# A new order of VectorE's work in each slot of the first stage of a graph kernel

**Profiler page.** How to read it: one execution, slowest core, us unless ns; L and a number is a source line. 1 busy time by engine, 2 the same in 40 slices (tenths; PEclk the granted TensorE clock), 3 DMA queues, 4 the chain that set the end, 5 groups by cost and what they waited for, 6 DMA issues and landing times. The chain is left out here.

```text
span 3537.9 us, 56214 instructions
## 1 busy us (share of the span) xinstructions
PE 3382.1 (96%) x14230; PEld 2619.8 (74%) x14230; DVE 2839.0 (80%) x4921; ACT 2338.5 (66%) x14070; POOL 1810.3 (51%) x2379
## 2 busy tenths in 40 slices
PE   7999998999998999999999999999999999689999
PEld 5666665666565788878788888888888888578888
DVE  5565555655544899999999999999999999568897
ACT  1111111211122799989999999999999999688997
POOL 3212111211112565766656666566666665678886
PEclk9999999999999999999999999999999999899999
DMA  7766566666658767567665676657756656587775
GB/s 266 282 230 230 209 232 243 242 214 231 247 186 226 188 157 176 126 145 173 158 151 131 158 181 161 160 134 163 181 134 167 139 133 169 172 306 248 253 257 198
DMA packets 345402, 685.80 MB, mean 194 GB/s; under 512 B 38990, under 2 KB 252856, under 8 KB 323512
## 3 DMA queue, kind: packets, MB, share of 16 engines
q1 hardware_dynamic: 289088, 594.50, 58.1%
q0 software_dynamic: 21504, 53.31, 4.8%
q10 hardware_dynamic: 34480, 34.34, 2.9%
HBM read 444.01 MB, written 256.18 MB: 198 GB/s over the span
## 5 line engine op out<-in xcount | busy, mean ns | idle before, releaser
L1233 ACT ACTIVATE junk<-psum_a 128x128 f32<-128x128 f32 x6144 | 1606.7, 292 | 200.7 <-PE psum_a L1137 134.3
L1233 ACT ACTIVATION_READ_ACCUMULATOR junk<-psum_a 128x1 f32 x6144 | 1365.6, 223 | 0.0
L1178 DVE TENSOR_REDUCE group_sum<-psum_d 128x56 f32<-128x896 f32 x1024 | 1111.3, 1085 | 85.5 <-PE psum_d L1137 46.0
L1137 PE MATMUL psum_d<-v_t,pk 128*128 128x512 f32 x1920 | 754.2, 393 | 0.0
L1285 POOL DMA_INDIRECT sum_dram<-total,idx_all x512 | 505.9, 988 | 228.2 <-POOL total L1296 124.1
L989 POOL TENSOR_TENSOR own<-whole 128x256 f32<-128x256 f32 x128 | 113.0, 883 | 867.2 <-DVE own_mixed L787 533.6
L745 ACT COPY whole<-ring 128x256 f32<-128x256 f32 x128 | 47.6, 372 | 721.7 <-PE ring L660 721.7
L1136 PE MATMUL psum_d<-u_t,pk 128*128 128x512 f32 x1280 | 504.5, 394 | 6.8 <-issue 5.7
L688 PE MATMUL wide<-shared,h 128*128 128x512 f32 x1024 | 493.8, 596 | 0.0
L1137 PE MATMUL psum_a<-v_t,pk 128*128 128x512 f32 x1152 | 453.7, 394 | 0.0
L1597 ACT ACTIVATE masked<-masked,of_u,half_sign 128x128 f32<-128x128 f32 x1024 | 399.8, 481 | 61.6 <-POOL masked L1534 61.6
(11 more groups left out here) (225 smaller groups left out, 5576.9 us busy)
## 6 DMA issues: line engine op xcount, KB each, us to landing
rows_dram<-split SPq DMA_DIRECT2D x128, 512.0 KB, 3.2
sum_dram<-zero SPq DMA_DIRECT2D x128, 512.0 KB, 4.0
u_t<-rows_dram SPq DMA_DIRECT2D x64, 1024.0 KB
shared<-sum_dram SPq DMA_DIRECT2D x64, 1024.0 KB, 5.7
first_u<-rows_dram SPq DMA_DIRECT2D x62, 1024.0 KB
pk<-pick_dram SPq DMA_DIRECT2D x448, 128.0 KB, 2.7
whole_dram<-whole SPq DMA_DIRECT2D x128, 256.0 KB, 3.4
pick_dram<-first_v SPq DMA_DIRECT2D x128, 256.0 KB, 3.4
```

The lines of the kernel that those rows point to most:

```text
L1137: return nc.tensor.matmul(dst, pk[n % PKS][:, SLOTS + at:SLOTS + at + P], part(v_t[n % VG][:], b, LB), start=False, stop=True)
L1178: nc.vector.tensor_reduce(out_[:, :, 1:EG], in_[:, :, GW:LATE].rearrange("p b (g k) -> p b g k", k=GW), AX, ALU.add, apply_absolute_value= ...
L1233: last = nc.scalar.activation(junk[:, a % RING_A, k * LATE:(k + 1) * LATE], psum_a[a % RING_A][:, k * LATE:(k + 1) * LATE], ACT.Abs, accum ...
```

**Timings so far.**

| | before |
|---|---|
| time, median of 3 | 3538.75 us (3537.7 to 3539.83) |
| profiled execution, its time | 3539.98 us |
| its span | 3537.9 us |
| PE busy in the span | 3382.1 us (96%) |
| DVE busy in the span | 2839.0 us (80%) |
| PE / DVE busy, 600 to 1000 us | 372.07 / 229.95 us |
| mean granted TensorE clock of the run | 0.987 |

**Reference program.**

```python
pre_u = einsum('bud,dk->buk', h, W1[:d])
pre_v = einsum('bvd,dk->bvk', h, W1[d:])
hidden = relu(pre_u[:, :, None, :] + pre_v[:, None, :, :] + b1)
S = sigmoid(einsum('buvk,ko->buvo', hidden, W2)[..., 0] + b2[0])
a_t = einsum('buv,bud->bvd', S * A_a, h)
m_t = einsum('uv,bud->bvd', A_m, h) * h
z_t = beta1 * h + beta2 * (einsum('bvd,de->bve', a_t, Wa) + ba) + beta3 * (einsum('bvd,de->bve', m_t, Wm) + bm)
```

**Patch.** In each slot the order on VectorE was: drain, low halves, own sums, both pairs' picks. It becomes: drain, first pair's picks, low halves, second pair's picks, own sums. The first step of the first pair (`start_pick`) stands ahead of the drain's wait. No other engine's program is changed.

```diff
                         for s in range(NT):
+                            def start(q):
+                                if 0 <= q < len(pairs):
+                                    start_pick(pairs[q])
+
+                            def end(q):
+                                if 1 <= q <= len(pairs):
+                                    pick_v(pairs[q - 1])
+                                if 0 <= q < len(pairs):
+                                    if pairs[q] == PAIRS // 2 + 3:
+                                        take_acc(PAIRS // 2 - 1)
+                                    pick_u(pairs[q])
+
                             g = b * NT + s
+                            start(2 * s - 1)
                             dve.wait_ge(ring_full[1], USES * b + s + 1)
                             waits(dve, rows_stored[g % RW], 32 * (g // RW))
                             waits(dve, slot_free, g - RW + 1)
                             TT(whole[:, g % RW, 1, :], ring[:, BANK:BANK + CW], b1_all[:], ALU.add).then_inc(ring_free[1], 1)
+                            end(2 * s - 1)
                             if s >= 1:
                                 low(b, s - 1)
+                            start(2 * s)
+                            end(2 * s)
                             if s >= 2:
                                 take_own(b, s - 2)
-                            for q in (2 * s - 1, 2 * s):
-                                if 0 <= q < len(pairs):
-                                    p_ = pairs[q]
-                                    start_pick(p_)
-                                    if q:
-                                        pick_v(p_ - 1)
-                                    if p_ == PAIRS // 2 + 3:
-                                        take_acc(PAIRS // 2 - 1)
-                                    pick_u(p_)
-                                elif q == len(pairs) and q:
-                                    pick_v(pairs[q - 1])
```

**Outcome.** The edit cost 1.3% of the run time.

| | before | after |
|---|---|---|
| time, median | 3539.29 us (4 runs, 3537.7 to 3540.75) | 3583.9 us (4 runs, 3582.97 to 3585.04) |
| ratio | | 1.0126, 95% interval 1.0109 to 1.0144 |
| start of the last `mT x Wm` group, end of the first stage | 1108.64 us | 1150.58 us |

A forecast was written before the change was run, and what follows sets the result against it. TensorE sets the first stage's pace, waiting for VectorE's picks, which wait for stores. Loop growth of 4.5 us a batch less 1.1 returned nets 3.4, 44 us over 13 batches, taken as 40: 3578 us, range 3552 to 3602.

The forecast's parts named there:

- What binds: First stage, 150 to 1000 us: TensorE waits 59.1 us for VectorE's pick, VectorE 122.7 us for old picks' stores.
- The 4.7 us from the end of the low halves to the second pair stay: VectorE's slot loop: row and pick stores issue after the low halves; the 4.7 us until the second pair stay unchanged.
- The loop grows by 1.5 us in each of three slots: First pair and own sums leave the store's shadow: about 1.5 us per binding slot, three a batch, 4.5 us.
- About 1.1 us come back in the last such slot: First pair's rank product no longer behind low halves and own sums: about 1.1 us back once; net 3.4 a batch.
- Batches with less other work have slack, so I take 40 us: Over the 13 batches with picks: slack in those with less other work lowers the added 44 us to 40 us.
- The way to the other side: If stores rarely bind, earlier first picks remove most of TensorE's 59 us waits: about 3495 us; faster by over 0.2%, 0.13.

**Why the prediction was right, and where it was off.**

The prediction gave 3578 us (3552 to 3602) and slower; measured were 3583.9 us, 44.6 us above before. The mechanism was right; two terms of its sum were off and partly made up for each other.

**The main cause.** A pick (the 0/1 matrix of one pair of blocks) lies in one of four buffers. VectorE makes two pairs' picks in a slot. A pick can be started only when the store of the pick four earlier has landed, and SyncE issues that store behind the row stores, which wait for VectorE's low halves. So there is a loop on VectorE: low halves of the rows (`low`), 4.7 us of issue and landing, the slot's second pair, other work, the next drain of PSUM, the next low halves. TensorE then waits for the pick. The old order did the first pair and the own sums (`take_own`) inside the 4.7 us, the new one outside them. That this loop is the cause is shown by two kernels with the new order: with eight pick buffers it took 3445.94 us, and with the pick stores issued ahead of the row stores 3449.52 us. The old order with eight buffers took 3451.67 us. Once the loop is open, the new order costs nothing.

- **What binds.** The prediction said that TensorE stands for VectorE's pick and VectorE for the store, about three times a batch. Right: both waits grew together, from 59.1 to 90.5 us and from 122.7 to 168.2 us, in 150 to 1000 us. In the whole stage VectorE waits 38 times in either kernel, 130.8 us before and 183.0 after.
- **The 4.7 us from the end of the low halves to the second pair stay.** Right: 4.68 us before, 4.69 after in the same batch.
- **The loop grows by 1.5 us in each of three slots.** Right: in one batch (batch 10) the time from drain to drain grew by 1.52, 1.87 and 1.48 us, 4.87 in all against the 4.5 expected. Over batches 2 to 14 these three slots grew by 60.9 us, 4.7 a batch (3.3 to 6.4), against 58.5 by the prediction. The two parts of the growth are separable: with the first pair moved alone the kernel took 3562.03 us, with the own sums moved alone 3552.79 us.
- **About 1.1 us come back in the last such slot, as the first pair's rank product no longer stands behind other work; net 3.4 us a batch, 44 us.** Right in total: batches 2 to 14 together, from the second `mT x Wm` group to the fifteenth, went from 912.88 to 955.29 us, 42.4 us or 3.3 a batch, and batch 15, without picks, took 56.05 us in both. The return was sized too small. The slots behind the three became 20.6 us shorter in 13 batches, 1.6 us a batch and not 1.1, and unevenly, by 0.0 to 3.1 us; the first two gaps between drains became 1.9 us longer. In batch 10, whose loop grew by 4.87 us, 2.73 us came back, and the whole batch grew by 2.41 us (74.30 to 76.71). What sets the return of a single batch was not traced.
- **"Batches with less other work have slack, so I take 40 us."** This step failed. Batch 14, which has only eight pairs and none of the other work, grew by 3.3 us, as the mean; the others grew by 2.2 to 5.0 us. The loop binds in every batch with picks: VectorE waits for an old pick's store three times in each of batches 2 to 13 and twice in batch 14, in both kernels. Without the discount the sum would have stood at 44 us, against 42.4 in these batches and 44.6 in all. That it comes this close is in part luck, as the growth and the return were both larger than it had them.
- **The way to the other side, 3495 us by earlier first picks.** It did not come, as the pick's buffer was what bound. Where eight buffers leave the pick's buffer free, the new order took 5.7 us less than the old one (3451.67 to 3445.94), not 59: there the old order keeps only 1.6 us of TensorE's waits for the pick. Of the 5.7 us the first stage shows 3.9 (its last `mT x Wm` group starts at 1013.63 in place of 1017.51 us).
- **What the sum had no term for.** TensorE's clock, and what its products take around a stand. In the changed kernel TensorE did nothing from about 770.1 to 772.4 us and then ran under a lower granted clock (columns as above):

```profile
769.00:772.20 3.20, 1.06 (x4) 0.23 (x2) 1.00 (x4) 0.00 (x0) 0.00 (x0) 1.00 1.04 395
772.50:775.50 3.00, 3.00 (x7) 1.35 (x7) 3.00 (x8) 0.00 (x0) 1.72 (x2) 0.55 0.01 4
```

  The mean of 0.55 says that most of the 3 us ran at the lower of its two levels, 1.2 GHz; the engine had stood still for 2.3 us before. The kernel before shows the same behind a stand of 2.27 us; the first two lines below are its eight row products in one slot and in the next:

```profile
731.03 1.90 PE L660 MATMUL ring<-W_k,shared 128*128 128x256 f32 x8
739.96 3.44 PE L660 MATMUL ring<-W_k,shared 128*128 128x256 f32 x8
...
737.40:739.60 2.20, 0.00 (x0) 0.00 (x1) 2.13 (x8) 0.00 (x0) 0.93 (x2) 1.00 0.17 58
739.60:743.40 3.80, 3.77 (x10) 3.13 (x11) 0.72 (x3) 0.89 (x2) 0.00 (x0) 0.55 1.05 382
740.50:742.50 2.00, 2.00 (x6) 1.56 (x5) 0.00 (x0) 0.60 (x2) 0.00 (x0) 0.50 1.03 375
```

  The eight row products took 3.44 us there, and 1.90 at the full clock. The granted clock reads 0.50 from 740.50 to 742.50 us, where TensorE is at work throughout. The Trainium skill, "TensorE: Matmul & The Clock Gate", section "What's actually happening", gives 1.2 GHz and 2.4 GHz as the clock of an idle and of a busy array; the readings of 0.50 and 1.00 agree. Such a stand did not always bring the lower clock: of 13 stands of 2.30 to 2.33 us in the changed kernel's first stage six were followed by 3 us at a mean of 0.52 to 0.73, the other seven by 3 us at 1.00.

  Batches 2 to 14 as a whole, of the kernel before, of the changed one, and of the old order with eight buffers (columns as above):

```profile
139.71:1052.59 912.88, 846.12 (x3328) 568.61 (x3327) 521.75 (x1247) 164.91 (x301) 149.18 (x221) 0.99 0.64 227
```

```profile
139.24:1094.53 955.29, 854.03 (x3328) 571.78 (x3327) 516.35 (x1247) 164.88 (x301) 172.77 (x221) 0.97 0.61 217
```

```profile
138.80:961.46 822.66, 818.17 (x3329) 565.61 (x3327) 523.43 (x1247) 165.04 (x301) 151.12 (x221) 1.00 0.71 252
```

  Of the 42.4 us that the change adds here, 34.5 are idle time of TensorE and 7.9 busy time on the same work. Of the 90.2 us that eight buffers take from the old order, 62.3 are idle time and 28.0 busy time. The clock is only a part of the 28.0: added up stretch by stretch, about 24 us of these batches ran at the lower level in the kernel before, about 48 in the changed one and none with eight buffers. Half of such a time is lost, so the clock can account for at most 12 of the 28.0 us. What the other 16 are was not isolated, nor how much of the changed kernel's lower clock reached its time.

**What to carry to other kernels.**

When an engine waits for a buffer, follow the buffer's whole way back, issuing queue included. Here work that ran while the engine would have waited for a transfer was free, and moving it ahead of what triggers the transfer, or behind what the transfer releases, added it to the loop at full length. Before reordering, look for the link that doesn't belong in the loop: here it was two stores queued behind an unrelated wait, and moving one line of SyncE's program was worth 134 us on the changed kernel (3583.9 to 3449.52), and left it 90 us faster than the kernel before. This loop was told by waits that kept their number, 38, and grew in length, while the busy times of TensorE and VectorE hardly moved.

**What the runs showed of the hardware.**

- The time from a pick store's issue (256 KB) to the start of the operation that waited for it was 3.4 and 3.7 us (767.79 to 771.20 us, and 737.54 to 741.26 us), also where the stores were issued in another order.
- Some stands of TensorE of only 2.3 us, but not all, were followed by stretches at the lower clock. After one of 2.27 us eight row products took 3.44 us in place of 1.90.
- Removing waits shortened this kernel by more than their length. In batches 2 to 14 of the old order, 62.3 us of TensorE's idle time and 28.0 us of its busy time went on the same work; of the latter the clock can account for at most 12.
